# Phases doubled as wrapping 32-bit integers on GpSimd, exponent products moved to VectorE, and the front stages reordered, in a fused tower kernel on eight cores

### Which function is being tuned?

```python
dt = jnp.exp(log_dt)
A = -jnp.exp(inv_A_real) + 1j * A_imag        # (128, 64)
dtA = A * dt[:, None]
Cc = (Bc[None, :, :] * Cc) * (jnp.exp(dtA) - 1.0) / A
V = jnp.exp(dtA[:, :, None] * jnp.arange(1024))
h = 2.0 * jnp.einsum('chn,hnl->chl', Cc, V).real   # (16, 128, 1024)
h = h + attention(layernorm(h))   # causal, 32 heads of 32, 8 key/value groups
h = h + experts(layernorm(h))     # softmax over 64, top 8, mixed biases
```

### What does the change do?

- The phases of steps 1 to 64 are 32-bit integers in which a full turn is 2^32, so that sums wrap by themselves. VectorE writes the first one; GpSimd fills the rest by doubling, six levels in two groups of pairs (16 and 48), each level waiting for the one before. The eight GpSimd products and VectorE's sixteen instructions for the fractions are gone.
- ScalarE reads the integers directly, with the scale divided by 2^32.
- The exponent products are made on VectorE, from a rate held in PSUM, for chunks 2 to 7 (before: GpSimd, chunks 3 to 5). The Exp over them is done in two instructions, between the third and the fourth phase part. The sum of channels goes from GpSimd to VectorE.
- ScalarE's order is new: `positions` begins after the sixth phase part, where it used to begin after the eighth and the decays.
- The column sums of two weights go to bank 3 and wait for VectorE's first tables. The first load of B no longer waits for that of C. Five temporary tiles lie in space of `x_t`.

```diff
--- before.py
+++ after.py
@@ -23,6 +23,7 @@
 
 PH_E0, PH_RUN = 0, L0
 NPH = PH_RUN + MID + 1
+PH_ONE = PH_RUN + 1
 PH_FIRST = PH_RUN + 2
 NDEC = L1 + L0
 NJ = T // 2
@@ -46,15 +47,16 @@
 INV_TURN = float(1.0 / (2.0 * np.pi))
 TURN_IN = 6.283185
 ROUND = 1.5 * 2.0 ** 23
+TURN = 2.0 ** 32
 RSQRT_MAGIC = float(0x5F3759DF)
 
 PHASE_PARTS = 8
 PJ = NJ // PHASE_PARTS
-NRUN = NPH - PH_FIRST
 E1_BUFS = 4
 NEG_BUFS = 3
-FRAC_BUFS = 5
-DEC_EARLY, DEC_BATCH = 3, 6
+TURN_GROUPS = [(0, 2 * PJ), (2 * PJ, NJ)]
+DOUBLINGS = 6
+DEC_EARLY, DEC_MID, DEC_BATCH = 2, 4, 8
 ROOT2 = float(np.sqrt(2.0))
 
 STACK = 3
@@ -121,7 +123,7 @@
 
 
         ea = ExitStack()
-        steps = sb("steps", [P, NPH + NDEC], stack=ea)
+        steps = sb("steps", [P, PH_FIRST + NDEC], stack=ea)
         cos_t = sb("cos_t", [P, NJ, NPH], stack=ea)
         sin_t = sb("sin_t", [P, NJ, NPH], stack=ea)
         dec = sb("dec", [P, NJ, L1], stack=ea)
@@ -132,19 +134,22 @@
         k_im = sb("k_im", [P, CJ, L0, NC], stack=ea)
         k_re = sb("k_re", [P, CJ, L0, NC], stack=ea)
         sin_neg = [sb(f"sin_neg{n}", [P, CJ, MID], stack=ea) for n in range(NEG_BUFS)]
-        frac = [sb(f"frac{n}", [P, PJ, NRUN], stack=ea) for n in range(FRAC_BUFS)]
+        turns = sb("turns", [P, NJ, MID], I32, stack=ea)
         c_all = sb("c_all", [P, 2, NJ, NC], stack=ea)
         c_sum = sb("c_sum", [P, NJ, NC], stack=ea)
-        e0_re = sb("e0_re", [P, NJ, L0], stack=ea)
-        e0_im = sb("e0_im", [P, NJ, L0], stack=ea)
-        e_tmp = sb("e_tmp", [P, NJ, L0], stack=ea)
-        e_imag = sb("e_imag", [P, NJ, L0], stack=ea)
-        dec_in = sb("dec_in", [P, NJ, L0], stack=ea)
+
+        def early(l, at, width):
+
+            flat = x_t[:, l, :, :].rearrange("p c t -> p (c t)")[:, at:at + NJ * width]
+            return flat.rearrange("p (j w) -> p j w", w=width)
+
+        e0_re, e0_im = early(1, 0, L0), early(1, NJ * L0, L0)
+        e_tmp, e_imag = early(2, 0, L0), early(2, NJ * L0, L0)
+        dec_in, frac_first = early(3, 0, L0), early(3, NJ * L0, PH_FIRST)
         whole_first = e1_re[3][:, :, :].rearrange("p j l -> p (j l)")[:, 0:NJ * PH_FIRST].rearrange("p (j l) -> p j l", l=PH_FIRST)
-        frac_first = sb("frac_first", [P, NJ, PH_FIRST], stack=ea)
-        steps_i = sb("steps_i", [P, NPH + NDEC], I32, stack=ea)
+        steps_i = sb("steps_i", [P, PH_FIRST + NDEC], I32, stack=ea)
         pars = sb("pars", [P, 5, NJ], stack=ea)
-        small_names = ["dt", "em", "u", "ar", "em2", "aim2", "tnh", "sh", "q2", "xr", "xi", "t0", "t1"]
+        small_names = ["dt", "em", "u", "ar", "em2", "aim2", "tnh", "sh", "q2", "xr", "xi", "t0", "t1", "s1"]
         small = sb("small", [P, len(small_names), NJ], stack=ea)
         sm = {n: small[:, k, :] for k, n in enumerate(small_names)}
         for k, n in enumerate(["ldt", "inva", "aim", "bre", "bim"]):
@@ -226,7 +231,7 @@
                 for k, n in enumerate(["den", "nr", "ni", "yr", "yi", "m", "fr", "fi"])}
         dec0 = bank[3][:, :].rearrange("p (j l) -> p j l", l=L0)
         tab_re, tab_sum, tab_dif = (bank[n][:, :].rearrange("p (j l) -> p j l", l=L0) for n in (4, 5, 6))
-        whole = bank[7][:, 0:PJ * NRUN].rearrange("p (j n) -> p j n", n=NRUN)
+        rate = bank[0][:, 0:NJ]
 
 
         def coefs(g, k):
@@ -236,7 +241,8 @@
             return bank[7][:, 0:k * GCOLS].rearrange("p (j l c) -> p j l c", l=L0, c=NC)
 
         par_loaded = sem("par_loaded")
-        b_c_loaded = sem("b_c_loaded")
+        b_loaded = sem("b_loaded")
+        c_loaded = sem("c_loaded")
         raw_loaded = [sem(f"raw_loaded{n}") for n in range(SLOTS)]
         tables_loaded = sem("tables_loaded")
         const_set = sem("const_set")
@@ -251,7 +257,9 @@
         u_ready = sem("u_ready")
         squares_ready = sem("squares_ready")
         half_sine_ready = sem("half_sine_ready")
+        turns_begun = sem("turns_begun")
         turns_ready = sem("turns_ready")
+        tables_begun = sem("tables_begun")
         exponents_ready = sem("exponents_ready")
         channels_summed = sem("channels_summed")
         decay_ready = sem("decay_ready")
@@ -382,8 +390,8 @@
         @block.sync
         def _(sp):
             sp.dma_start(pars[:, 0:3, :], par[:, 0:3, :]).then_inc(par_loaded, 16)
-            sp.dma_start(pars[:, 3:5, :], par[:, 3:5, :]).then_inc(b_c_loaded, 16)
-            sp.dma_start(c_all[:, :, :, :], c_in).then_inc(b_c_loaded, 16)
+            sp.dma_start(pars[:, 3:5, :], par[:, 3:5, :]).then_inc(b_loaded, 16)
+            sp.dma_start(c_all[:, :, :, :], c_in).then_inc(c_loaded, 16)
 
             def load_weight(n):
                 if n >= SLOTS:
@@ -428,7 +436,7 @@
         def _(pool):
             g = nc.gpsimd
 
-            for (a, n, step, base) in ((PH_E0, L0, L1, MID), (PH_RUN, MID + 1, 1, 0), (NPH, L1, 1, 0), (NPH + L1, L0, L1, 0)):
+            for (a, n, step, base) in ((PH_E0, L0, L1, MID), (PH_RUN, 2, 1, 0), (PH_FIRST, L1, 1, 0), (PH_FIRST + L1, L0, L1, 0)):
                 g.iota(steps_i[:, a:a + n], pattern=[[step, n]], base=base, channel_multiplier=0).then_inc(steps_counted, 1)
             g.memset(half_pi[:, :], float(np.pi / 2)).then_inc(const_set, 1)
             g.memset(ones[:, :], 1.0).then_inc(const_set, 1)
@@ -446,16 +454,14 @@
             g.affine_select(out=above_bf[:, :], in_=above_bf[:, :], compare_op=ALU.is_ge, fill=NEG,
                             base=0, pattern=[[-1, P]], channel_multiplier=1).then_inc(const_set, 1)
 
-            def turn_part(n):
-                js = slice(n * PJ, (n + 1) * PJ)
-                g.tensor_tensor(cos_t[:, js, PH_FIRST:NPH], bcast(sm["u"][:, js], 2, NRUN),
-                                bcast(steps[:, PH_FIRST:NPH], 1, PJ), ALU.mult).then_inc(turns_ready, 1)
-
-            def exponents(c):
-                j0, k = CHUNKS[c]
-                js = slice(j0, j0 + k)
-                g.tensor_tensor(dec[:, js, :], bcast(sm["ar"][:, js], 2, L1),
-                                bcast(steps[:, NPH:NPH + L1], 1, k), ALU.mult).then_inc(exponents_ready, 1)
+            def double_turns(n):
+
+                js = slice(*TURN_GROUPS[n])
+                for level in range(DOUBLINGS):
+                    w = 2 ** level
+                    g.tensor_tensor(turns[:, js, w:2 * w], turns[:, js, 0:w], bcast(turns[:, js, w - 1], 2, w), ALU.add)                     .then_inc(turns_ready, 1)
+                    if level < DOUBLINGS - 1:
+                        pool.wait_ge(turns_ready, n * DOUBLINGS + level + 1)
 
             def powers(c):
                 (j0, k), u = CHUNKS[c], c % E1_BUFS
@@ -473,15 +479,9 @@
                 pool.wait_ge(neg_ready, c + 1)
                 g.tensor_tensor(e1_im[u][:, 0:k, lo], sin_neg[c % NEG_BUFS][:, 0:k, :], dec[:, js, lo], ALU.mult).then_inc(e1_ready, 1)
 
-            pool.wait_ge(steps_ready, 1)
-            pool.wait_ge(u_ready, 1)
-            pool.wait_ge(angle_ready, 1)
-            for n in range(PHASE_PARTS):
-                turn_part(n)
-            pool.wait_ge(b_c_loaded, 32)
-            g.tensor_tensor(c_sum[:, :, :], c_all[:, 0, :, :], c_all[:, 1, :, :], ALU.add).then_inc(channels_summed, 1)
-            for c in range(DEC_EARLY, DEC_BATCH):
-                exponents(c)
+            pool.wait_ge(turns_begun, 1)
+            for n in range(len(TURN_GROUPS)):
+                double_turns(n)
             for c in range(NCH):
                 powers(c)
             pool.wait_ge(positions_summed, 2 * NCH)
@@ -540,16 +540,16 @@
 
             act.wait_ge(const_set, 1)
 
-            def phases(n, angle, js, cols):
-                act.wait_ge(angle_ready, n + 1)
-                a.activation(cos_t[:, js, cols], angle, ACT.Abs).then_inc(trig_ready, 1)
-                a.activation(sin_t[:, js, cols], angle, ACT.Sin, scale=-TURN_IN).then_inc(trig_ready, 1)
+            def phases(n, angle, cos, sin, turn):
+                a.activation(cos, angle, ACT.Abs).then_inc(trig_ready, 1)
+                a.activation(sin, angle, ACT.Sin, scale=-TURN_IN / turn).then_inc(trig_ready, 1)
                 act.wait_ge(trig_ready, 3 * n + 1)
-                a.activation(cos_t[:, js, cols], cos_t[:, js, cols], ACT.Sin, bias=half_pi[:, 0:1], scale=-TURN_IN)\
-                 .then_inc(trig_ready, 1)
+                a.activation(cos, cos, ACT.Sin, bias=half_pi[:, 0:1], scale=-TURN_IN / turn).then_inc(trig_ready, 1)
 
             def phase_part(n):
-                phases(n + 1, frac[n % FRAC_BUFS][:, :, :], slice(n * PJ, (n + 1) * PJ), slice(PH_FIRST, NPH))
+                js = slice(n * PJ, (n + 1) * PJ)
+                act.wait_ge(turns_ready, DOUBLINGS * (1 if n < 2 else 2))
+                phases(n + 1, turns[:, js, :], cos_t[:, js, PH_ONE:NPH], sin_t[:, js, PH_ONE:NPH], TURN)
 
             def negate_sines(c):
 
@@ -563,14 +563,14 @@
             def decays_at_once(c0, c1):
 
                 js = slice(CHUNKS[c0][0], sum(CHUNKS[c1 - 1]))
-                act.wait_ge(exponents_ready, c1 - c0)
```

(109 more changed lines are left out.)

### Where does the old version spend its time?

The page is one execution under the profiler, slowest core; times in us unless marked ns, Lnnn a source line. Parts: engine busy times, 40 slices in busy tenths (PEclk is TensorE's granted clock), DMA queues, the critical chain, the costliest instruction groups (busy, mean ns, idle before and its releaser), DMA issues.

```text
span 181.0 us, 3409 instructions; the slowest of 8 cores (178.9 to 181.0 us)
## 1 busy us (share of the span) xinstructions
PE 145.2 (80%) x1264; PEld 122.7 (68%) x1264; DVE 137.9 (76%) x284; ACT 95.3 (53%) x195; POOL 110.7 (61%) x108
## 2 busy tenths in 40 slices
PE   0059000699997889999999997999998999999882
PEld 0059000699996879999999997875435585888730
DVE  4599989999999816967527699786798866655673
ACT  5999939999955237646204433426616330111550
POOL 5499999099999921999916980362497249001100
PEclk9999999999999999999999999999999999999995
DMA  4889000000000000188765789823820000000006
GB/s 59 251 179 326 5 2 2 0 5 4 0 4 0 4 0 4 21 227 227 224 221 151 208 223 211 175 103 82 206 62 4 0 0 0 0 4 0 2 0 232
DMA packets 8736, 15.49 MB, mean 86 GB/s; under 512 B 3024, under 2 KB 4304, under 8 KB 8720
## 3 DMA queue, kind: packets, MB, share of 16 engines
q1 hardware_dynamic: 8720, 15.27, 31.4%
HBM read 11.08 MB, written 1.05 MB: 67 GB/s over the span
## 4 chain that ended last, share of the span: by engine, by line
PE 55%; POOL 13%; DVE 7%; ACT 6%; issue 4%; DVEq 0%; ACTq 0%; POOLq 0%
PE bank L1143 8%; PE bank L1135 4%; PE bank L1292 4%; PE bank L1167 4%; PE bank L1169 4%; PE bank L1168 4%; PE bank L1293 4%; PE bank L1294 4%; POOL e_im L472 3%; POOL e_im L474 3%; POOL e_re L470 3%; POOL e_re L469 3%; PE bank L1113 3%; PE bank L1268 2%; PE bank L1311 2%
## 5 line engine op out<-in xcount | busy, mean ns | idle before, releaser
L376 POOL TENSOR_TENSOR w_lo<-raw,w_hi 128x1024 fp32r<-128x1024 f32 x16 | 37.7, 2378 | 15.0 <-ACT w_hi L616 14.9
L1113 PE MATMUL bank<-g_re,e_re 64*128 64x128 f32 (+1 forms) x256 | 27.1, 287 | 17.3 <-DVE g_im L814 15.2
L1113 PEld LDWEIGHTS bank<-g_re,e_re 64*128 64x128 f32 x256 | 21.3, 199 | 18.0 <-issue 15.4
L1113 PE MATMUL bank<-g_im,e_im 64*128 64x128 f32 (+1 forms) x256 | 26.5, 281 | 0.0
L1113 PEld LDWEIGHTS bank<-g_im,e_im 64*128 64x128 f32 x256 | 21.2, 197 | 0.0
L833 DVE BATCH_NORM_STATS2 bst<-bank 128x6 f32<-128x512 f32 x20 | 12.9, 689 | 9.4 <-PE bank L1135 8.6
L616 ACT ACTIVATE w_hi<-raw 128x1024 fp32r<-128x1024 f32 x16 | 16.5, 1053 | 4.8 <-DMA raw<-w_q 4.8
L1167 PE MATMUL bank<-xt_hi,w_hi 128*128 128x256 f32 x64 | 18.8, 294 | 0.0
L1168 PE MATMUL bank<-xt_lo,w_hi 128*128 128x256 f32 x64 | 18.1, 283 | 0.0
L1169 PE MATMUL bank<-xt_hi,w_lo 128*128 128x256 f32 x64 | 18.1, 282 | 0.0
L504 POOL TENSOR_SCALAR_AFFINE_SELECT p_t<-p_t 128x1024 f32<-128x1024 f32 x8 | 8.7, 1092 | 13.2 <-ACT p_t L672 13.2
(11 more groups left out here) (185 smaller groups left out, 399.1 us busy)
## 6 DMA issues: line engine op xcount, KB each, us to landing
raw<-w_q SPq DMA_DIRECT2D x8, 512.0 KB, 5.7
raw<-w_out SPq DMA_DIRECT2D x8, 512.0 KB, 4.9
q_stack<-q_hi SPq DMA_DIRECT2D x16, 128.0 KB, 2.8
q_stack<-q_lo SPq DMA_DIRECT2D x8, 128.0 KB, 2.7
out<-h SPq DMA_DIRECT2D x4, 256.0 KB, 2.1
c_all<-c_in SPq DMA_DIRECT2D x1, 640.0 KB, 7.4
wkv<-w_kv SPq DMA_DIRECT2D x1, 512.0 KB, 8.6
bo_all<-bo SPq DMA_DIRECT2D x1, 512.0 KB, 4.0
```

The lines of the kernel that those rows point to most:

```text
L376: ops.tensor_tensor(w_lo[:, n % KD, :], raw[n % SLOTS][:, :], w_hi[:, n % KD, :].bitcast(F32), ALU.subtract)\
L1113: ins = mm(bank[u * 2 + h][:, cols], e1[c % E1_BUFS][rows, i, :], gt[u][rows, cols], start=first, stop=not first, skip_group_check=True)
```

### What were the times without the change?

| what | before |
|---|---|
| measured, median of 3 runs (lowest, highest) | 185.43 us (183.6, 197.35) |
| profiled execution's own time | 182.68 us |
| span of its slowest core, and of all cores | 181.0 us, 178.9 to 181.0 us |
| busy share: PE, DVE, ACT, POOL | 80%, 76%, 53%, 61% |
| first coefficients done on DVE, first chunk matmul on PE | 33.06 us, 33.21 us |
| last chunk matmul done on PE | 66.85 us |
| after that the own rows' transposes begin | 67.74 us |

### Did it help?

The edit cost 5.2% of the run time.

The change was measured as slower: 193.28 us (median of 4 executions, 192.83 to 194.14) against 184.56 us (median of 4, 183.6 to 197.35). The ratio is 1.052, interval 1.048 to 1.056. In most executions of either kernel all cores agree within 3 us; in some, two or more cores run some 16 us longer at a granted clock of 0.81, and the ratio sets executions of the new kernel in which that happened (all four) against executions of the old one in which it did not (three of four).

A forecast was written before the change was run, and what follows sets the result against it. GpSimd was taken to bound the chunks; with a shorter front and no 4.88 us idle time it would end near 57.5 us, 7 us earlier, everything behind moving up: from 185.4 us to 178.2 us, range 175.0 to 182.3 us.

The forecast's parts named there:

- GpSimd bound the old kernel's chunks: Chunk stage: GpSimd's powers start at 20.75 us, and its last eight chunks run without a gap to 64.67 us.
- its front would be shorter: GpSimd ahead of the powers: 8.0 us of products, 1.5 of sums, 4.4 of exponents leave; powers start 2.4 us earlier.
- The twelve integer additions: GpSimd's front: dependent additions over 4032 elements, 1.4 ns an element and 0.4 us an instruction, about 11 us with waits.
- The strongest way to the other side: GpSimd's front: additions twice as long an element or small ones far above 0.4 us; powers near 25 us, kernel about 184.
- the idle time of 4.88 us: GpSimd after three chunks, at 31.7 us: waits for ScalarE's Exp; goes, with decays of chunks 2 to 7 done near 26.
- TensorE has some microseconds of slack behind each chunk: Chunk stage: TensorE and the positions have some microseconds of slack, while GpSimd would end near 57.5 us.
- the old 2.2 us behind GpSimd: End of the chunks: the old kernel's last chunk matmuls end at 66.85 us, 2.2 us after GpSimd.
- everything behind it moves up; nothing there changes: Work behind the chunks, attention stages included: starts earlier as GpSimd ends 7 us earlier, itself unchanged.
- The size of the gain: Whole kernel: from 185.4 us to 178.2 us, with GpSimd ending 7 us earlier; faster by over 2% 0.83.

### Why was the prediction wrong?

The prediction was 178.2 us, with 0.83 for a gain of over 2%; measured were 193.28 us and a ratio of 1.052. The main cause of the measured outcome is TensorE's clock: in each of the four measured executions two cores or more had a mean clock of 0.82 to 0.85 and ended at 190.5 to 192.4 us. In the profiled one, cores 6 and 7 fell near 39.5 us and ended at 190.7 and 190.8 us, while cores 4 and 5, with the same program at 1.00, ended at 174.8 and 174.5 us. Another chip shows it from the other side: the unaltered new kernel took 176.41 us there, in five executions without such a fall, and the old one, in which cores fell to that level in all of nine executions, 200.4 us.

- **Right: GpSimd bound the old kernel's chunks, and its front would be shorter.** The twelve integer additions were put at 11 us and took 10.17; the powers were to start 2.4 us earlier, at 18.3 us, and started 3.45 us earlier, at 17.30. The strongest way to the other side, integer additions that take twice as long, did not come.
- **Right: the idle time of 4.88 us would go.** ScalarE's Exp moved from 34.30 to 21.02 us, and GpSimd ran without a gap to 56.35 us (forecast: 57.5; before: 64.67).
- **Wrong: TensorE has some microseconds of slack behind each chunk, so that GpSimd still sets the chunks' end.** At 0.81 TensorE itself was the chain from 34.28 to 61.31 us. At 1.00, on core 4 of the same execution, it was the chain for the last 10.1 us of the chunks, and its matmuls never waited for GpSimd's powers; ahead of that the chain ran through ScalarE. The old chain ran through GpSimd until 62 us. This step alone would have moved the time little: the last chunk matmul was to end at 59.7 us (57.5 us, and the old 2.2 us behind GpSimd) and ended at 59.46.
- **Wrong: "everything behind it moves up; nothing there changes."** This is the step that put the time out of its range. The work behind did move up: on a core without a fall the attention's transposes begin at 60.33 us and not at 67.74, and the core ends at 174.8 and not at 181.0. But its pace depends on the granted clock, and matmuls of 391 ns on core 4 took 433 ns on core 6, which fell. From the transposes to the end that is 128.6 us against 114.5 us. The prediction took the clock of one profiled execution, at 1.00 through the dense stages, as given. The three times before held the warning: two lay within 2 us of each other and one at 197.35 us.
- **The size of the gain, where the clock holds, was right, in part by luck.** On one other chip both kernels had executions without a fall: the new one four, in 176.36 to 177.11 us, the old one two, in 182.96 and 183.8 us, a ratio of 0.963; forecast were 178.2 / 185.4 = 0.961. On another, where 0.81 stretches came in the profiled execution and ended after 10 to 19 us, the ratio was 0.968, interval 0.963 to 0.973. The luck is that TensorE, which had taken over as the limit, ended the chunks at 59.46 us on core 4, 7.4 us earlier than before, close to where the forecast had them with GpSimd as the limit; GpSimd itself was done 8.3 us earlier on the slowest core, 7.2 by the forecast. If both kernels fall, the new one was still ahead in the one comparison there is: 193.3 us against the old one's single fallen execution of 197.35 us in the same measurement.
- **What gives the gain.** With the new front kept and only the chunk matmuls held back to 32 us the ratio was 0.992 to 0.997: most of the gain is lost if TensorE starts where it used to, as the buffers come free too late and GpSimd stands idle for 5 to 6 us. With the column sums at their old place, and no fall, the time is 176.0 to 176.4 us, that of the new kernel.

**What stays open** is what makes cores fall, and so whether the change had a hand in the four falls. On the first chip the new kernel fell in 4 of 4 executions and the old one in 1 of 4, which would come about by chance 7 times in 100. That it falls more often everywhere does not hold: on three other chips it fell in 0 of 13 executions and the old one, beside it, in 20 of 35. The chip matters (the old kernel fell in 0 of 13 executions on one and in 9 of 9 on another), and on one chip the kernel did (0 of 5 against 9 of 9). On the four later chips, kernels in which TensorE had stood idle for 7 to 17 us ahead of the dense stage fell in 31 of 75 executions, kernels with 1 to 3 us in 0 of 24; on the first chip the kernel with 1 to 3 us fell in 4 of 4. Nothing was found that explains both, and no fallen execution of the old kernel was profiled.

The Trainium skill, page "TensorE: Matmul & The Clock Gate", section "Seeing it yourself", describes a peak-current limiter that grants 13/16 of the clock, 1.95 GHz, once three cores of a die run dense matmuls, takes the whole die, and holds while the load lasts. By that rule all eight cores would have been at 0.81 in both kernels. The level is the one of the traces (0.81), and on the first chip it did last to the end; but there cores 6 and 7 fell while cores 4 and 5 of their die did not, on two other chips no core of the new kernel fell, and on a third the stretches ended within 19 us while the matmuls went on. The measurements decide: in these runs the level came to pairs of cores, at times to all of a die, and often to none.

### What carries over to other kernels?

When a multi-core kernel is bound by TensorE behind the part you change, read the clock of every core in every execution before you read the ratio: two cores at 0.81 cost 16 us here, more than twice what the whole front gained. One measurement on one chip gave +5%, three others gave -3%, -11% and -12% (the last two because the old kernel fell), for the same two programs; cores of one execution that differ only in clock tell what the program itself does. A single outlier of the time before (197.35 us beside 183.6 us) is a second level that the next kernel may meet in every execution, so a forecast needs a branch for it.

### What was not expected of the hardware?

- The 0.81 level came to cores in pairs (0 and 1, 2 and 3, 4 and 5, 6 and 7): in one execution of the new kernel only cores 2 and 3 stood at 190.9 us, all others at 172.9 to 174.5 us.
- How long it lasts differs by chip: 147 us on the first, to the end of TensorE's work; 10 to 19 us on another, in one profiled execution of the new kernel, where cores 6 and 7 had a second stretch between 100 and 120 us.
- That chip also granted levels of 0.95 and 0.85 in place of 1.00 to cores 0 to 3 of one execution, for all of the dense stages outside the 0.81 stretches; the core at 0.85 ended at 184.7 us where its neighbours ended at 174 to 176 us.
- ScalarE reads 32-bit integers at the pace of floats: Abs over 512 elements took 0.62 us from integers, and 0.62 us over 504 from floats.
